# Seven of the sixteen key and query projections computed transposed in full fp32, the first steps reordered, and the router's columns centred on the chip

### What is the reference?

```python
x = x + xattn(layernorm(x), ctx, mask, position_bias, ln_weight, w_q, w_k, w_v, w_out)
x = x + ffn(layernorm(x), route_w, A, Bw)
# xattn: x is [128, 512] on each core, ctx [128, 512], the four weights 4096 x 512
h = rmsnorm(hidden) * ln_weight
q, k, v = h @ w_q.T, ctx @ w_k.T, ctx @ w_v.T          # 32 heads of 128
score = softmax(where(mask, q @ k.T + position_bias, -inf))
return hidden + (score @ v) @ w_out.T
# ffn
logits = x @ route_w.T
route_weight = one_hot(argmax(logits)) * max(logits)
return ((route_weight[:, :, None] * (x @ A)) @ Bw)
```

### What was edited?

Seven projections (k0, k1, k7, q0, q1, q2, q3: DIRECT) are no longer split: their weights are packed by head on the host, and TensorE takes the raw fp32 weights as the stationary operand and the fp32 context or normalised x as the moving one, sixteen 128x128x128 products for a group of four heads. The result is turned already, so one ScalarE copy takes it to k_t or q_t, and the copy to rows, the four transposes and the second copy fall away. Their raw slots come free when TensorE has used them. The first steps are reordered (k0, k1, then the turning of x, v0 mixed with q0), k_t has two buffers, and x is turned into an fp32 tile which is split later. The last group begins with q and has k, v and the held output unit in another order. ScalarE does all roundings of weights and VectorE all subtractions (before, GpSimd made two of these in the first group). The means of the router's columns are subtracted from router_sb by VectorE in group 6, in place of a correction of the logits in the tail.

```diff
-BETWEEN_FIRST = 16
 STAY_WARM = 12
 EPS = 1e-5
 MASKED = 1e30
-LEAST = -3e38
-ROUTER_GROUP = NG - 2
-FIRST_UNITS = 2
+ROUTER_GROUP = 6
+DIRECT = {("k", 0), ("k", 1), ("k", 7), ("q", 0), ("q", 1), ("q", 2), ("q", 3)}
...
+    def turn(w, g):
+        return [] if (w, g) in DIRECT else [("turn_" + w, g)]
     k, q, v = ([(w, 0, c, 1) for c in range(C)] for w in "kqv")
-    order = k[:2] + [("turn_x",)] + k[2:] + q + [("turn_k", 0)] + v[:2] + [("turn_q", 0)] + v[2:] + [("scores", 0)]
-    for g in range(1, NG):
+    later_k = [("k", 1, c, 1) for c in range(C)]
+    (q1, q2), (v1, v2), (o1, o2) = (pair(w, 1 - (w == "o")) for w in "qvo")
+    order = k + later_k + [("turn_x",)] + v[:1] + q[:2] + v[1:2] + q[2:] + v[2:]
+    order += [("scores", 0), ("norm", 0)] + q1 + q2 + [("turn_p", 0)] + v1 + [("heads", 0)] + v2 + o1 + [("scores", 1)] + o2
+    for g in range(2, NG):
         (k1, k2), (q1, q2), (v1, v2), (o1, o2) = (pair(w, g - (w == "o")) for w in "kqvo")
-        order += k1 + [("norm", g - 1)] + k2 + q1 + q2 + [("turn_p", g - 1), ("turn_k", g)]
         if g < NG - 1:
-            order += v1 + [("heads", g - 1), ("turn_q", g)] + v2 + o1 + [("scores", g)]
+            order += [("norm", g - 1)] + k1 + k2 + q1 + [("turn_p", g - 1)] + turn("k", g) + q2 + v1 + [("heads", g - 1)] + turn("q", g) + v2 + o1 + [("scores", g)]
             order += o2 if g < NG - 2 else []
         else:
             held, last_o = pair("o", g - 2)[1], [("o", g - 1, c, 1) for c in range(C)]
-            order += held + [("turn_q", g), ("heads", g - 1), ("scores", g)] + v1 + [("norm", g)] + v2 + last_o[:1]
-            order += [("turn_p", g)] + last_o[1:3] + [("heads", g)] + last_o[3:] + sum(pair("o", g), [])
+            order += [("norm", g - 1)] + q1 + q2 + k1 + [("turn_p", g - 1)] + k2 + [("heads", g - 1)] + turn("q", g) + v1 + [("scores", g)] + v2 + [("norm", g)] + held
+            order += last_o[:2] + [("turn_p", g)] + last_o[2:3] + [("heads", g)] + last_o[3:] + sum(pair("o", g), [])
         if g == ROUTER_GROUP:
-            order += [("router_sums",)]
+            order += [("router_mean",)]
     return order
...
-POOL_HIGHS = set()
-FIRST_POOL_HIGHS, FIRST_POOL_LOWS = set(), {2, 6}
-DVE_HIGHS, FIRST_DVE_HIGHS = {("o", 2)}, set()
...
+SPLIT_UNITS = [m for m, unit in enumerate(UNITS) if unit[:2] not in DIRECT]
+SPLIT_NO = {m: n for n, m in enumerate(SPLIT_UNITS)}
...
+JUST_IN_TIME = (1, 2)
+HIGHS_AHEAD, LOWS_AHEAD = ((0, 2), (7, 3), (10, 2), (18, 3), (32, 4), (65, 5)), ((0, 1), (17, 3), (68, 4))
...
+                    if m - RAW_SLOTS in SPLIT_NO:
+                        wait_split(sp, m - RAW_SLOTS)
+                    else:
+                        sp.wait_ge(unit_used, m - RAW_SLOTS + 1)
...
+            def move_projected(w, g, bank):
+                used = 2 * (g - 1 if w == "k" else g)
+                if used > 0:
+                    act.wait_ge(scores_done, used)
+                part, ready = (k_t[:, g % 2, :], k_t_ready) if w == "k" else (q_t[:], q_t_ready)
+                nc.scalar.copy(part, bank[:]).then_inc(ready, 1)
+            def move_direct(w, g):
+                act.wait_ge(unit_used, LAST_UNIT_NO[w, g] + 1)
+                move_projected(w, g, project_bank(w, g))
+            def move_turned(w, g):
+                act.wait_ge(turned, TURN_NO[w, g] + 1)
+                move_projected(w, g, turn_bank)
...
+            def move_x():
                 act.wait_ge(ln_scale_loaded, 16)
                 for c in range(C):
                     if c % 2 == 0:
                         act.wait_ge(x_turned, c // 2 + 1)
-                    last = nc.scalar.activation(xt_high[:, c, :], turned_x(c), ACT.Identity, scale=ln_scale[:, c:c + 1])
+                    last = nc.scalar.activation(xt[:, c, :], turned_x(c), ACT.Identity, scale=ln_scale[:, c:c + 1])
                     if c % 2:
-                        last.then_inc(xt_high_ready, 1)
+                        last.then_inc(xt_ready, 1)
+            def high_x():
+                act.wait_ge(xt_ready, 2)
+                nc.scalar.copy(xt_high[:], xt[:]).then_inc(xt_high_ready, 1)
...
-            for m in range(FIRST_UNITS):
-                round_unit(m)
-            root(0)
             for step in STEPS:
                 if step in UNIT_NO:
+                    if step == STEPS[0]:
+                        root(0)
+                    if step == ("v", 0, 1, 1):
+                        nc.scalar.activation(warm[:, 1:2], ident[:, 0:1], ACT.Exp)
+                    last = UNIT_NO[step] == LAST_UNIT_NO[step[:2]]
+                    if step[:2] in DIRECT and last and step[1] in JUST_IN_TIME:
+                        move_direct(*step[:2])
                     for m in highs_at(UNIT_NO[step]):
-                        if m in ACT_HIGH_NO and m >= FIRST_UNITS:
-                            round_unit(m)
-                    if step == ("k", 0, 1, 1):
-                        nc.scalar.activation(warm[:, 1:2], ident[:, 0:1], ACT.Exp)
-                    if step[0] in "kq" and UNIT_NO[step] == LAST_UNIT_NO[step[:2]]:
-                        move_rows(step[0], step[1])
-                    if step[0] == "v" and step[1] and UNIT_NO[step] == LAST_UNIT_NO[step[:2]]:
+                        round_unit(m)
+                    if step[:2] in DIRECT and last and step[1] not in JUST_IN_TIME:
+                        move_direct(*step[:2])
+                    if step[0] in "kq" and step[:2] not in DIRECT and last:
+                        move_rows(*step[:2])
+                    if step[0] == "v" and UNIT_NO[step] == LAST_UNIT_NO[step[:2]]:
                         move_values(step[1])
+                    if step == ("v", 0, 0, 1):
+                        high_x()
...
             def low_x():
-                for c in range(C):
-                    if c % 2 == 0:
-                        dve.wait_ge(xt_high_ready, c // 2 + 1)
-                    last = nc.vector.scalar_tensor_tensor(xt_low[:, c, :], turned_x(c), ln_scale[:, c:c + 1], xt_high[:, c, :].bitcast(F32),
-                                                          ALU.mult, ALU.subtract)
-                    if c % 2:
-                        last.then_inc(xt_low_ready, 1)
+                dve.wait_ge(xt_high_ready, 1)
+                nc.vector.tensor_tensor(xt_low[:], xt[:], xt_high[:].bitcast(F32), ALU.subtract).then_inc(xt_low_ready, 1)
...
+                    if step == ("k", 2, 2, 2):
                         low_x()
-                    if step == ("q", 0, 3, 1):
+                    if step == ("q", 0, 1, 1):
                         make_mask()
-                    if step == ("q", 4, 0, 2):
+                    if step == ("q", 4, 2, 2):
...
+                elif step[0] == "router_mean":
+                    dve.wait_ge(router_mean_ready, 1)
+                    nc.vector.tensor_tensor(router_sb[:], router_sb[:], router_mean[:].unsqueeze(1).to_broadcast([P, C, E * R + E]),
+                                            ALU.subtract).then_inc(router_centred, 1)
...
-            then(nc.vector.tensor_scalar(minus_mean, mean, -1.0, None, ALU.mult))
-            dve.wait_ge(router_sums_ready, 1)
-            then(nc.vector.tensor_scalar(routes[:], router_sums[:], minus_mean, None, ALU.mult))
-            nc.vector.memset(gate[:, 0:1], 0.0)
+            inner, logits = heads_bank[:, 0:E * R], heads_bank[:, E * R:E * R + E]
             dve.wait_ge(routed, 1)
             dve.wait_ge(rank_ready, 1)
-            then(nc.vector.tensor_tensor_reduce(logits[:], heads_bank[:, E * R:E * R + E], routes[:, E * R:], 1.0, LEAST,
-                                                ALU.add, ALU.max, best))
-            nc.vector.scalar_tensor_tensor(ranked[:], logits[:], best, rank[:], ALU.is_equal, ALU.mult).then_inc(ranked_ready, 1)
-            nc.vector.tensor_tensor(inner[:], heads_bank[:, 0:E * R], routes[:, 0:E * R], ALU.add).then_inc(ranked_ready, 1)
-            dve.wait_ge(ranked_ready, 2)
+            then(nc.vector.tensor_reduce(best, logits, AX.X, ALU.max))
+            then(nc.vector.scalar_tensor_tensor(ranked[:], logits, best, rank[:], ALU.is_equal, ALU.mult))
             then(nc.vector.tensor_reduce(top, ranked[:], AX.X, ALU.max))
             nc.vector.scalar_tensor_tensor(weighted[:].rearrange("p (e r) -> p e r", e=E),
                                            ranked[:].unsqueeze(2).to_broadcast([P, E, R]), top,
-                                           inner[:].rearrange("p (e r) -> p e r", e=E), ALU.is_equal, ALU.mult).then_inc(weighted_ready, 1)
+                                           inner.rearrange("p (e r) -> p e r", e=E), ALU.is_equal, ALU.mult).then_inc(weighted_ready, 1)
...
+            def project_direct(w, g, b, n):
+                m = UNIT_NO[w, g, b, n]
+                wait_loaded(pe, m)
+                if b == 0:
+                    wait_bank(w, g)
+                    if w == "k":
+                        pe.wait_ge(ctx_loaded, 16)
+                    else:
```

(138 more changed lines are left out.)

71 lines of the change are left out of this document (23 added, 48 removed).

### What did one profiled run look like?

One profiled execution on the slowest core, in us unless ns is written; L12 is line 12 of the kernel. 1 busy time (PEld: TensorE's weight loads), 2 busy tenths in 40 slices (PEclk: granted clock), 3 DMA queues, 4 the chain that ended last, 5 costly groups with the idle time before them and its releaser, 6 DMA issues.

```text
span 139.4 us, 2215 instructions; the slowest of 8 cores (137.6 to 139.4 us)
## 1 busy us (share of the span) xinstructions
PE 130.1 (93%) x705; PEld 108.2 (78%) x705; DVE 117.7 (84%) x240; ACT 105.9 (76%) x203; POOL 18.0 (13%) x28
## 2 busy tenths in 40 slices
PE   5998898989999999999999799999999997999882
PEld 5985486758887988798889588888888885978871
DVE  0188779999979997999799998999798899599673
ACT  4268988798897789888888939988989695586240
POOL 3012304120030002100200030001900140000000
PEclk9999999999999999999999999999999999999999
DMA  5799999999999999999999999999999994000002
GB/s 96 184 314 288 336 340 303 346 348 332 334 324 337 329 283 319 316 352 328 353 326 341 295 358 346 326 290 300 339 336 349 310 334 160 9 0 0 0 5 75
DMA packets 12827, 37.14 MB, mean 266 GB/s; under 512 B 1680, under 2 KB 2064, under 8 KB 12816
## 3 DMA queue, kind: packets, MB, share of 16 engines
q1 hardware_dynamic: 12672, 36.94, 81.7%
q10 hardware_dynamic: 144, 0.07, 0.2%
HBM read 36.73 MB, written 0.26 MB: 265 GB/s over the span
## 4 chain that ended last, share of the span: by engine, by line
DVE 40%; DMA 26%; ACT 12%; PE 12%; issue 7%; SPq 0%; DVEq 0%; ACTq 0%
DVE low L485 27%; DMA raw<-in_weights 26%; ACT probs L377 6%; ACT high L349 5%; DVE probs L506 2%; DVE high L479 2%; DVE heads_low L511 2%; PE heads_bank L755 1%; PE turn_bank L806 1%; DVE factor L502 1%; PE heads_bank L802 1%; PE project_bank L688 1%; DVE small L531 1%; PE project_bank L693 1%; PE project_bank L689 1%
## 5 line engine op out<-in xcount | busy, mean ns | idle before, releaser
L485 DVE TENSOR_TENSOR low<-raw,high 128x1024 fp32r<-128x1024 f32 (+1 forms) x70 | 80.4, 1180 | 8.0 <-ACT high L349 7.7
L349 ACT CAST high<-raw 128x1024 fp32r<-128x1024 f32 (+1 forms) x64 | 59.4, 952 | 10.6 <-DMA raw<-in_weights 10.4
L656 PE MATMUL project_bank<-high,ct_high 128*128 128x512 f32 x64 | 26.8, 419 | 0.1
L658 PE MATMUL project_bank<-high,ct_low 128*128 128x512 f32 x64 | 25.1, 393 | 0.0
L657 PE MATMUL project_bank<-low,ct_high 128*128 128x512 f32 x64 | 25.0, 391 | 0.0
L293 POOL TENSOR_TENSOR probs<-bias_in,mask_add 128x512 f32<-128x512 f32 x8 | 11.7, 1458 | 82.0 <-DMA bias_in<-in_bias 82.0
L377 ACT ACTIVATE probs<-probs,neg_max 128x128 f32<-128x128 f32 x32 | 12.5, 391 | 6.8 <-DVE neg_max L496 6.8
L658 PEld LDWEIGHTS project_bank<-high,ct_low 128*128 128x128 f32 x64 | 12.0, 188 | 2.7
L656 PEld LDWEIGHTS project_bank<-high,ct_high 128*128 128x128 f32 x64 | 12.0, 188 | 2.4 <-DVE low L485 0.5
L656 PE MATMUL project_bank<-high,xt_high 128*128 128x512 f32 x32 | 13.1, 410 | 0.8 <-DVE xt_low L552 0.4
L657 PEld LDWEIGHTS project_bank<-low,ct_high 128*128 128x128 f32 x64 | 12.1, 189 | 1.9
(11 more groups left out here) (127 smaller groups left out, 186.2 us busy)
## 6 DMA issues: line engine op xcount, KB each, us to landing
raw<-in_weights SPq DMA_DIRECT2D x56, 512.0 KB, 18.1
raw<-in_weights SPq DMA_DIRECT2D x16, 256.0 KB, 7.6
bias_in<-in_bias SPq DMA_DIRECT2D x8, 256.0 KB, 17.5
router_sb<-in_router SPq DMA_DIRECT2D x1, 272.0 KB, 17.6
ct_in<-in_ctx_t SPq DMA_DIRECT2D x1, 256.0 KB, 3.4
x_in<-in_x SPq DMA_DIRECT2D x1, 256.0 KB, 5.4
lora_sb<-in_lora_b SPq DMA_DIRECT2D x1, 256.0 KB, 18.6
out<-y SPq DMA_DIRECT2D x1, 128.0 KB, 1.8
```

The costliest lines, as they stand in the source:

```text
L349: nc.scalar.copy(high[:, m % SPLIT_SLOTS, columns(m)], raw[:, m % RAW_SLOTS, columns(m)]).then_inc(act_high, 1)
L485: nc.vector.tensor_tensor(low[:, n, cols], raw[:, m % RAW_SLOTS, cols], high[:, n, cols].bitcast(F32), ALU.subtract).then_inc(dve_low, 1)
L656: nc.tensor.matmul(project_bank(w, g)[:], rows_high[:, c, :], w_high, start=(c == 0), stop=False)
L658: last = nc.tensor.matmul(project_bank(w, g)[:], rows_low[:, c, :], w_high, start=False, stop=(c == C - 1))
```

### What were the times without the change?

| | |
|---|---|
| time, median of 3 (lowest to highest) | 142.62 us (141.84 to 143.88) |
| profiled execution: its own time, its span | 141.39 us, 139.4 us |
| spans of the cores | 137.6 to 139.4 us |
| busy TensorE / VectorE / ScalarE / GpSimd | 130.1 / 117.7 / 105.9 / 18.0 us |
| granted TensorE clock | 0.995 to 1.000 on the cores |
| weights queue | 36.94 MB; HBM read and written at 265 GB/s over the span |
| VectorE subtractions `low` | x70, 80.4 us, mean 1180 ns |
| ScalarE roundings `high` | x64, 59.4 us, mean 952 ns |
| chain of waits by engine | VectorE 40%, DMA 26%, ScalarE 12%, TensorE 12% |

### What was predicted before the run?

It took TensorE, VectorE, ScalarE and weight loads as nearly full, the chain 40% VectorE and 26% DMA. Front 2 + 1 + 1.2 less 0.6 for fp32 products gave 3.6 us off 142.6: 139.0 us, range 136.0 to 142.0.

### What happened to the run time?

Run time went up by 10.2%.

The changed kernel took 156.75 us (median of 6, 156.33 to 157.07) against 142.28 us before (6, 141.43 to 143.88): a ratio of 1.102, 95% interval [1.0944, 1.1096]. In each of the six executions some cores ran at a granted TensorE clock of 0.82 to 0.83 and took 153 to 155 us, while the others kept 0.98 or more and took 137 to 140 us. Which cores fell changed from one execution to the next; they fell in pairs (0 and 1, 2 and 3, ...), 14 of the 24 pairs in all.

A forecast was written before the change was run, and what follows sets the result against it.

The forecast's parts named there:

- The fp32 product: Middle: 0.20 us each, sixteen 3.2 us against 2.8 plus up to 0.6 turning; about 0.3 us either way per projection.
- The forecast's own rival: Groups 4 to 6: ScalarE gets about 1 us more each and becomes the limit; fp32 products at 0.22 us; 143 us.
- Relieving VectorE: Middle: VectorE loses about 2.4 us per full projection and leaves the chain; DMA at 1.00 lets only 1 to 2 us through.
- The front: Start: direct fp32 keys fill the wait for normalised x; TensorE 2 to 4 us further on at group 1, 2 us counted.
- The tail: After the last group: the router's centring takes at most a few tenths of a us off.
- the end before it: Last group: turned k7, with v7 and held work moved behind the scores, should save 1 to 2 us.

### Why was the prediction wrong?

Forecast were 139.0 us and a gain; measured were 156.75 us against 142.28, 10% slower.

**The main cause is the granted clock of TensorE.** In the profiled execution four cores fell from 1.00 to 0.81 at 12.2 to 12.5 us and stayed there, and in all six pairs of cores had mean clocks of 0.82 to 0.83. The median span of the fallen cores was 154.4 us, that of the cores at full clock in the same executions 138.9 us: 15.5 us, and the slowest core makes the time. TensorE is busy for 15.00 of 15 us in the middle of the kernel, so it can't absorb this: a group with a direct q took 16.92 us on a fallen core and 14.47 to 14.81 us on one at full clock. The forecast's sum has no term for the clock. Its prices were read at the 1.00 of the kernel before and carried over, although the change altered what TensorE does in its first microseconds. That is the step that failed.

**What sets it off is, by timing and odds, mainly the direct fp32 products of k0 on real data.** On the profiled core the fall came 4.5 us after the first of them, before any other product of the change. With a pause placed between k0 and k1 all four fallen cores of the profiled execution fell at 11.6 to 12.0 us, before k1 had begun, two of them although a late load had broken k0 for 1 us. With zeros in place of the context rows of both, at the same instructions and order, 0 of 4 executions fell; with zeros for k1 only 6 of 12, for k0 only 2 of 12, with k0 and k1 split again (and TensorE partly idle and at half clock there) 1 of 10. The kernel before fell in 0 of 48 on the same three chips, although its split products fill TensorE just as densely from 40 us on. The four cores that passed the front at 1.00 in the profiled execution ran the direct products of q0 to q3 and of k7 later without a fall. This is a matter of odds, not a switch, and k0 against k1 rests on the timing more than on the counts. No run moved k0 away from the warm-up, so whether that place matters is not shown. The two falls with k0's rows zero and the one with the split front have no trace, so what set those off is open. Open is also why one chip fell in 6 of 6 executions and another in 5 of 12 of the same kernel, and what the chip senses, which no run measures. On a fourth chip TensorE was at 0.81 on and off in the changed kernel, and the kernel before had mean clocks of 0.89 to 0.94 as well: a direct front is not the only way to lose clock.

The 0.81 lies between TensorE's two levels: 1.2 GHz, which the records show as 0.50 and which came and went with idleness in the kernel with the split front, and 2.4 GHz. The Trainium skill, "TensorE: Matmul & The Clock Gate", Part 1, describes a third state behind this row, a peak-current limiter at 13/16 (0.8125) of the clock, held while the load lasts, and not tripped by all-zero operands. By that rule, both the level and the result with zeros agree with the runs, though only the moving operand was zero here and the weights were not. The hold does not agree everywhere: on the fourth chip a core went from 0.81 to 1.00 while TensorE was busy for 4.00 of 4 us. The Trainium skill also says there that the whole die falls and that sustained dense products on all cores should be budgeted at this clock. Here the measurement differs on the chips with lasting falls, since single pairs of cores fell and the kernel before kept all eight cores at 0.95 or more in its 42 executions on two chips, and at 0.99 or more in the profiled one on the first. On the fourth chip the four cores of one die did go down together, at 15.1 to 15.4 us.

**The fp32 product was sized too small.** The forecast took 0.20 us from the scores, where only four stand together, and so called the direct projections nearly neutral. In a row of eight one takes 1.78 / 8 = 0.22 us. Sixteen take 3.56 us, against 12 x 0.227 = 2.72 us of split products and 0.44 us of turning: 0.4 us more for each projection, 2.8 us for seven, where the sum had 0.6. The same core took 14.36 and 14.07 us for two groups before and 14.81 and 14.47 us with a direct q, at full clock in both. The forecast's own rival had named 0.22 us as the price at which the gain is lost.

**Relieving VectorE was worth little.** The forecast counted on 1 to 2 us less since VectorE had 40% of the chain. It did leave the chain (1%), and its busy time went from 117.7 us on the profiled core before to 97.9 us on a core at full clock after. But TensorE was full beside it: groups without a direct projection took 14.27, 14.27 and 14.07 us on that core, from scores to scores, against 14.49, 14.08 and 14.07 us before. The share of the chain told who was waited for last, not how far behind the next limit was.

**The front gave nearly nothing.** Direct products did start earlier, at 7.40 us instead of 8.01 on the same core. But k0 and k1 took 7.5 us, and then TensorE waited 1.15, 0.80 and 0.86 us for low parts of v0 whose loads had come late. Core 4, after the change:

```profile
7.40 7.65 PE L636 MATMUL project_bank<-ct_in,raw 128*128 128x128 f32 x64
...
16.64 0.50 PE L651 MATMUL project_bank<-high,ct_high 128*128 128x512 f32 x1 [1.15 <-DVE low L470]
...
20.35 0.49 PE L651 MATMUL project_bank<-high,ct_high 128*128 128x512 f32 x1 [0.80 <-DVE low L470]
```

The first scores began at 25.48 us with k1 done. Before, that core began them at 22.46 us without k1, which was worth 2.72 + 0.44 = 3.16 us more: 25.62. The forecast had 2 us here; measured is about 0.1.

**The tail was right, the end before it was not.** With the router centred beforehand, the time from the addition of the second half of z to the last issue of a store went from 137.29 - 131.40 = 5.89 us to 136.33 - 130.65 = 5.68 us: 0.2 us, and at most a few tenths had been forecast. The turned k7 and the new order of the last group should have saved 1 to 2 us besides. From the start of the scores of group 6 to the end of the span, tail included, the median core took 29.9 us before and 29.5 us at full clock after: 0.4 us, half of it the tail.

**Half of the rival came true.** It had ScalarE as the new limit from group 4 on, and the gain lost with fp32 products at 0.22 us. The price came. The limit did not: ScalarE got fuller, 14.23 of 15 us on a core at full clock, but those groups did not get longer, as the 14.27, 14.27 and 14.07 us above show.

In executions without a fall, on another chip, the change measured 0.991 [0.987, 0.995]: 1.3 us won, not 3.6. On the first chip even that does not show: in the two profiled executions the median span is 138.4 us for the four cores at full clock after, and 138.0 us before. So at full clock the change gave between nothing and a third of the forecast, and the clock turned the outcome over.

### What carries over to other kernels?

When a change alters what TensorE works on, or how densely it starts, on all cores at once, treat the granted clock as a term of the sum. Look at the clock of each core in several executions and on more than one chip, because the time is that of the slowest core and the odds of a fall differ from chip to chip. And before paying TensorE to relieve another engine, see in the windows whether TensorE itself has room: at 15.00 of 15 us it had none, and 0.4 us per projection came straight onto each group. Price an instruction from as long a row of them as the trace has.

### What was not expected of the hardware?

- The granted clock can settle at 0.81 for the rest of a kernel, 142 us here, on pairs of cores: in the changed kernel 14 of 24 pairs on one chip and 6 of 48 on another, while the neighbours kept 1.00.
- It fell at 11.6 to 12.5 us on the eight cores with a lasting fall in a trace, on one of them 0.1 to 0.2 us after TensorE had gone idle, so a pause of 0.7 us behind 3.7 us of work did not prevent it.
- The values of the moving operand seem to matter beside the instructions: zeros for k0 or for k0 and k1, in the same order, gave 2 falls in 16 executions, real data in both or in k0 16 in 32.
- One chip lowered the mean clock of all kernels, to 0.89 to 0.94 in the one before, and took 147.36 us for what others ran in 142.3 to 144.1 us. In the changed kernel it was at 0.81 and back at 1.00 several times, with TensorE full.
- At 0.81 a split product takes 0.263 us from start to start instead of 0.227, a factor of 1.16, and the direct products 1.20, less than the 1.00 / 0.81 = 1.23 of the clock.
